# Preparing the first quad of a graph network alone, and aggregating its first layer straight from the normalised input

## Chip, core and metric

The kernel runs on one core of one Trainium2 chip. Its engines are TensorE (PE in the profile; its weight loads are PEld), VectorE (DVE), ScalarE (ACT), GpSimd (POOL) and SyncE (SP), which here only issues transfers. The metric is the device time of one execution in microseconds (us).

## What is computed

64 graphs of 128 nodes with 128 features go through four graph layers, each on the normalised and rectified input and each added to it. The change touches the first of them, a gated recurrent network of five layers l:

```python
h = jnp.maximum(_layernorm(x, axis=-1), 0.0)
# L0: A = (adj != 0)
for l in range(5):
    m = jnp.einsum('bnd,de->bne', h, weight[l])
    agg = jnp.einsum('bij,bid->bjd', A, m)
    h = _gru_cell(agg, h, w_ih, w_hh, b_ih, b_hh)
x = x + h * mask[..., None]
```

The cell is r, z = sigmoid(...), n = tanh(i_n + r * h_n), h = (1 - z) * n + z * h. The three further layers (L1 to L3) follow in the same form.

## The kernel before

**Tiling.** 16 graphs are a round (four rounds), four graphs a quad (four quads to a round). A tile of a quad is 128 x 512. The main loop has 80 steps: in every round five layers by four quads, so n = 20 * round + 4 * layer + quad. A step has two slots (2n and 2n + 1), and the function `beside(slot)` of each engine lists the work of other layers and rounds that is put there: `due(slot, ...)` says which. While round r is in its recurrent layers, the layers L1 to L3 of round r - 1 and the preparation of round r + 1 run beside it. Each engine has its own instruction queue, written out in program order; semaphores (`wait_ge`, `then_inc`) join them, so an instruction that waits holds up all that stands behind it on its engine.

**One step n.** PE makes nine products of the state (`state_product` into H, R and Z), transposes the state of the next step (`turn_h(n + 1)`), does its `beside(2n)`, makes nine products of the message (`message_product` into R, Z and I), and aggregates the next step (`aggregate(n + 1)`, the product with the 0/1 matrix `edge`). ACT copies the state's H bank (`rh`), does `beside(2n - 1)`, copies the turned state (`turned_h`, tile `hn`), does `beside(2n)`, makes the upper half of the new state (`split_new`, `h_hi`), and then the tanh of R, the tanh of Z, the upper half of the aggregate (`g_hi`) and the tanh of I. DVE does `beside(2n)`, then six operations of 128 x 512: `rh` with R, I, `g_lo` of the next step, `zh`, `hd` and the new `h`. POOL subtracts the lower half (`low_half`, `h_lo`) and then does its `beside`. All fp32 products are done as three products of upper and lower halves.

**The first layer's state.** `norm_relu` (ACT) normalises `x_in` in place, with node as partition; `power` (POOL, four small operations) gives its scale and shift from DVE's `graph_stats` and `mean_variance`. `turn_first_norm` (PE) transposes it and `first_h` (ACT) copies it, doubled, to `hx`, feature as partition. In layer 0 `turn_h` transposes `hx` back to node as partition and `turned_h` copies it to `hn` for the aggregate. `split_first` (DVE) and `first_low_half` (POOL) make its halves.

**Start of the program.** x of all 16 graphs is loaded in two transfers, then eight weights, then the adjacency. All four quads are normalised and turned before the first step; the recurrent weights are turned on PE, copied by DVE, and `fold(0)` makes the first layer's message weight. `fold(1)` to `fold(4)` stand in slots 1 to 4. `shares` (DVE) stands in slot 7, the bias rows in slot 9.

## Time and profile before

| | |
|---|---|
| runs of the kernel before | 735.26, 735.71 and 737.56 us, median 735.71 us |
| the profiled execution's own time | 734.84 us |
| its span | 733.0 us |
| PE, DVE, ACT, POOL busy | 684.8 (93%), 564.6 (77%), 541.5 (74%), 300.4 us (41%) |
| mean granted PE clock | 0.994 of full |

The span is the stretch from the first to the last instruction; 1.84 us of the execution's own time lie around it. Busy shares are averages over stages with different limits: the first 22 us hold little PE work, and after that PE, DVE and the chains between ACT and POOL take turns at setting the pace.

### The profile page before, as it was taken

Reading aid. Unit: us, or ns where it says so; the run is one execution under the profiler, and the core shown is the slowest. Engines: PE = TensorE matmul, PEld = TensorE weight load, DVE = VectorE, ACT = ScalarE, POOL = GpSimd, SP = SyncE. Lnnn points to the kernel's source line nnn. Section 1 sums busy time; section 2 is a strip of 40 time slices with the busy share of each in tenths; the row PEclk is TensorE's granted clock in tenths of the full one; section 3 lists DMA queues with packets and bytes.
Section 4 is the critical chain, followed back from the end, with each engine's and each line's share of the span. In section 5 each row is a group of like instructions: output and inputs, shape, how many; then the busy total and the mean of one; then the engine's idle time right before and its main releaser. Section 6 shows DMA issues by size and latency. Waiting matters only on the chain.

```text
span 733.0 us, 12659 instructions
## 1 busy us (share of the span) xinstructions
PE 684.8 (93%) x4226; PEld 587.3 (80%) x4226; DVE 564.6 (77%) x1362; ACT 541.5 (74%) x1167; POOL 300.4 (41%) x427
## 2 busy tenths in 40 slices
PE   3999899989999989989999999989999998989986
PEld 2787788879888779878978868879878887978766
DVE  4689986888978886789988886798886786787334
ACT  5577788668788878667878978657888768647653
POOL 4322435464335443573244534573334225642412
PEclk9999999999999999999999999999999999999999
DMA  6520011200000020410000020110000000110001
GB/s 162 126 80 1 2 30 32 58 1 4 6 4 1 1 61 2 130 44 2 5 7 1 2 61 1 59 59 2 6 6 1 1 1 1 58 58 5 9 1 58
DMA packets 47624, 21.10 MB, mean 29 GB/s; under 512 B 9032, under 2 KB 47560, under 8 KB 47560
## 3 DMA queue, kind: packets, MB, share of 16 engines
q1 hardware_dynamic: 47560, 20.29, 10.3%
q8 instruction: 35, 0.57, 0.3%
q14 instruction: 29, 0.24, 0.1%
HBM read 15.27 MB, written 4.19 MB: 27 GB/s over the span
## 4 chain that ended last, share of the span: by engine, by line
PE 55%; DVE 19%; ACT 14%; issue 6%; POOL 4%; DMA 1%; DVEq 0%; SPq 0%; POOLq 0%; ACTq 0%
PE bank L404 9%; PE bank L406 9%; PE bank L405 9%; PE bank L399 6%; DVE rh L1353 3%; PE bank L390 3%; ACT x_in L704 2%; ACT xn L704 2%; DVE bank L1356 2%; PE bank L592 2%; PE bank L604 2%; PE bank L607 2%; POOL rstd L945 2%; ACT rh L901 2%; PE bank L555 2%
## 5 line engine op out<-in xcount | busy, mean ns | idle before, releaser
L961 POOL TENSOR_TENSOR h_lo<-h,h_hi 128x512 fp32r<-128x512 f32 x64 | 82.6, 1291 | 243.2 <-ACT h_hi L876 243.2
L1353 DVE SCALAR_TENSOR_TENSOR rh<-bank,rh 128x512 f32<-128x512 f32 x80 | 55.0, 688 | 87.0 <-ACT bank L909 86.9
L404 PE MATMUL bank<-h_hi,whh_hi 128*128 128x512 f32 x240 | 105.8, 441 | 12.9 <-DVE rh L1353 11.9
L404 PE MATMUL bank<-g_hi,wc_hi 128*128 128x512 f32 x240 | 102.6, 427 | 0.0
L406 PE MATMUL bank<-h_lo,whh_hi 128*128 128x512 f32 x240 | 95.0, 396 | 0.0
L405 PE MATMUL bank<-h_hi,whh_lo 128*128 128x512 f32 x240 | 94.5, 394 | 0.0
L406 PE MATMUL bank<-g_lo,wc_hi 128*128 128x512 f32 x240 | 94.4, 393 | 0.0
L405 PE MATMUL bank<-g_hi,wc_lo 128*128 128x512 f32 x240 | 93.7, 391 | 0.0
L399 PEld LDWEIGHTS bank<-edge,hn 128*128 128x128 f32 x640 | 83.6, 191 | 8.4 <-DVE edge L1061 2.0
L915 ACT ACTIVATE bank<-bank,bih 128x512 f32<-128x512 f32 x80 | 52.9, 661 | 45.2 <-DVE bank L1356 45.1
L399 PE MATMUL bank<-edge,hn 128*128 128x128 f32 x640 | 84.3, 274 | 1.6 <-DVE edge L1061 1.6
L704 ACT ACTIVATE xn<-x_res,shift,rstd 128x128 f32<-128x128 f32 x128 | 55.6, 487 | 34.0 <-POOL shift L947 34.0
L942 POOL TENSOR_TENSOR var_eps<-mv,eps_ln 128x4 f32<-128x4 f32 (+1 forms) x64 | 18.9, 295 | 141.2 <-DVE mv L1053 127.8
L404 PEld LDWEIGHTS bank<-h_hi,whh_hi 128*128 128x128 f32 x240 | 45.4, 189 | 29.6 <-DVE rh L1353 21.9
L880 ACT ACTIVATE g_hi<-bank 128x512 fp32r<-128x512 f32 x80 | 47.9, 599 | 28.4 <-PE bank L399 28.1
L872 ACT ACTIVATE hn<-bank 128x512 f32<-128x512 f32 x80 | 47.6, 596 | 22.6 <-PE bank L390 22.5
L1346 DVE TENSOR_TENSOR g_lo<-bank,g_hi 128x512 fp32r<-128x512 f32 x80 | 54.8, 685 | 11.5 <-ACT g_hi L880 11.3
L945 POOL TENSOR_TENSOR rstd<-var_eps,neg_half 128x4 f32<-128x4 f32 (+1 forms) x64 | 60.6, 947 | 5.0
L901 ACT ACTIVATE rh<-bank,bhh 128x512 f32<-128x512 f32 x80 | 54.7, 684 | 8.8 <-PE bank L406 8.6
L1342 DVE SCALAR_TENSOR_TENSOR h<-zh,hd 128x512 f32<-128x512 f32 x80 | 57.1, 714 | 2.8
L1356 DVE SCALAR_TENSOR_TENSOR bank<-rh,bank 128x512 f32<-128x512 f32 x80 | 55.7, 696 | 2.7
L911 ACT ACTIVATE gz<-bank,brz 128x512 f32<-128x512 f32 x80 | 55.1, 688 | 0.3
(168 smaller groups left out, 1668.1 us busy)
## 6 DMA issues: line engine op xcount, KB each, us to landing
x_in<-in_x SPq DMA_DIRECT2D x8, 512.0 KB, 5.4
adj_in<-in_adj SPq DMA_DIRECT2D x8, 512.0 KB, 5.0
x_res<-in_x SPq DMA_DIRECT2D x16, 256.0 KB, 2.8
out_x<-x_res SPq DMA_DIRECT2D x16, 256.0 KB, 2.3
xz<-x_res SPq DMA_DIRECT2D x16, 50.0 KB
w_sb<-in_L_gnn_W SPq DMA_DIRECT2D x1, 640.0 KB, 5.2
w_sb<-in_L_gnn_W SPq DMA_DIRECT2D x5, 128.0 KB, 5.1
rows<-in_adj SPq DMA_DIRECT2D x32, 0.6 KB
```

Of the source, the lines that this page charges most:

```text
L399: last = nc.tensor.matmul(TG[:, j * 128:(j + 1) * 128], hn[:, j, :], edge[:, q * QUAD + j, :], start=True, stop=True)
L404: nc.tensor.matmul(dst[:], w_hi, m_hi, start=start, stop=False)
L405: nc.tensor.matmul(dst[:], w_lo, m_hi, start=False, stop=False)
L406: return nc.tensor.matmul(dst[:], w_hi, m_lo, start=False, stop=stop)
L704: last = nc.scalar.activation(dst[:, b, :], src[:, b, :], ACT.Relu, bias=shift[i][:, b:b + 1], scale=rstd[i][:, b:b + 1])
L901: nc.scalar.activation(rh[:], H_BANK[:], ACT.Identity, bias=bhh[:, 2:3]).then_inc(sem["hb_ready"], 1)
L911: nc.scalar.activation(gz[n % 2][:], Z_BANK[:], ACT.Tanh, bias=brz[:, 1:2], scale=0.5).then_inc(sem["z_ready"], 1)
L945: nc.gpsimd.tensor_tensor(rstd[i][0:p, c], var_eps[i][0:p, c], neg_half[0:p, c], ALU.pow).then_inc(sem[f"ln{L}_pow"], 1)
L961: nc.gpsimd.tensor_tensor(h_lo[q][:], h[q][:], h_hi[q][:].bitcast(f32), ALU.subtract).then_inc(sem["h_lo_new"], 1)
L1342: nc.vector.scalar_tensor_tensor(h[q][:], zh[:], 0.5, hd[:], ALU.mult, ALU.subtract).then_inc(sem["h_new"], 1)
L1353: nc.vector.scalar_tensor_tensor(rh[:], R_BANK[:], 1.0, rh[:], ALU.add, ALU.mult).then_inc(sem["rh_ready"], 1)
L1356: nc.vector.scalar_tensor_tensor(I_BANK[:], rh[:], 0.5, I_BANK[:], ALU.mult, ALU.add).then_inc(sem["pre_ready"], 1)
```

## The change

Three things are done at once.

- **Loads.** The first quad's x is loaded in a transfer of its own, then the three weights that the fold needs, then the second quad's x, two biases, the first quad's adjacency, and only then the rest. After the start, x of the next round is loaded after the first layer's four aggregates of the present one, since these now read `x_in`; in SP's queue this load stands behind the first `load_zone`, ahead of the other three.
- **Start.** Quad 0 is prepared alone. Quads 1 to 3 follow in pieces: their norms ahead of and within step 0, their turning, splitting and edges in slots 0 to 4. `fold(1)` to `fold(4)` move from slots 1 to 4 to slots 4 to 7. The three weights that the fold doesn't need are turned after the first aggregate.
- **First layer's aggregate.** In layer 0 of every round `turn_h` and `turned_h` fall away; `aggregate` takes `x_in` as it lies. As `x_in` isn't doubled, the first layer's folded weight isn't halved.

```diff
+        def turns(n):
+            return n // STEPS * SPLITS + n % STEPS - QUADS + 1
...
-        N_EARLY, N_LATE = 8, 13
+        FOLD_FROM = 4
+        N_FOLD, N_EARLY, N_LATE = 3, 5, 13
...
-            load_x(0)
+            def load_first(dst, src, graphs, loaded):
+                sp.dma_start(dst[:, graphs], src[graphs].rearrange("b n d -> n b d")).then_inc(sem[loaded], 16)
+            load_first(x_in, x, cols(0), "x_first")
+            w = sem["fold_weights_loaded"]
+            sp.dma_start(wih_nat[:], w_ih.rearrange("(g c) e -> c g e", g=3)).then_inc(w, 16)
+            sp.dma_start(conv_nat[:], conv_w.rearrange("l d e -> d l e")).then_inc(w, 16)
+            sp.dma_start(whh_nat[:], w_hh.rearrange("(g c) e -> c g e", g=3)).then_inc(w, 16)
+            load_first(x_in, x, cols(1), "x_second")
...
-            sp.dma_start(conv_nat[:], conv_w.rearrange("l d e -> d l e")).then_inc(w, 16)
-            sp.dma_start(wih_nat[:], w_ih.rearrange("(g c) e -> c g e", g=3)).then_inc(w, 16)
-            sp.dma_start(whh_nat[:], w_hh.rearrange("(g c) e -> c g e", g=3)).then_inc(w, 16)
...
+            load_first(adj_in, adj, cols(0), "adj_first")
...
-            load_adjacency(0)
+            for q in (2, 3):
+                load_first(x_in, x, cols(q), "x_loaded")
+            load_first(adj_in, adj, cols(1), "adj_loaded")
+            load_first(adj_in, adj, slice(HALF, RG), "adj_loaded")
...
-                    for q in range(QUADS):
+                    load_zone(r - 1, 0)
+                if r + 1 < ROUNDS:
+                    sp.wait_ge(sem["ln0_turned"], r * QUADS + QUADS)
+                    sp.wait_ge(sem["g_made"], r * STEPS + QUADS)
+                    load_x(r + 1)
+                if r:
+                    for q in range(1, QUADS):
...
-                    if r == 0:
-                        sp.wait_ge(sem["ln0_turned"], QUADS)
-                        load_x(1)
...
-                if r + 2 < ROUNDS:
-                    sp.wait_ge(sem["ln0_turned"], (r + 1) * QUADS + QUADS)
-                    load_x(r + 2)
...
+                    if r == 0:
+                        pe.wait_ge(sem["adj_first"], 16)
...
             def turn_h(n):
...
-                r, layer, q = n // STEPS, n % STEPS // QUADS, n % QUADS
-                if layer == 0:
-                    pe.wait_ge(sem["hx_ready"], r * QUADS + q + 1)
-                    src = hx[q]
-                else:
-                    pe.wait_ge(sem["h_new"], n - QUADS + 1)
-                    src = h[q]
-                if n:
-                    pe.wait_ge(sem["g_lo_ready"], n)
-                for j in range(QUAD):
-                    last = nc.tensor.transpose(TG[:, j * 128:(j + 1) * 128], src[:, j * 128:(j + 1) * 128], ident[:])
+                if n % STEPS < QUADS:
+                    return
+                pe.wait_ge(sem["h_new"], n - QUADS + 1)
+                pe.wait_ge(sem["g_lo_ready"], n)
+                for j in range(QUAD):
+                    last = nc.tensor.transpose(TG[:, j * 128:(j + 1) * 128], h[n % QUADS][:, j * 128:(j + 1) * 128], ident[:])
...
             def aggregate(n):
...
-                pe.wait_ge(sem["hn_ready"], n + 1)
-                for j in range(QUAD):
-                    last = nc.tensor.matmul(TG[:, j * 128:(j + 1) * 128], hn[:, j, :], edge[:, q * QUAD + j, :],
+                    pe.wait_ge(sem["ln0_xn"], r * QUADS + q + 1)
+                    if n:
+                        pe.wait_ge(sem["g_lo_ready"], n)
+                else:
+                    pe.wait_ge(sem["hn_ready"], turns(n))
+                for j in range(QUAD):
+                    last = nc.tensor.matmul(TG[:, j * 128:(j + 1) * 128],
+                                            hn[:, j, :] if layer else x_in[:, q * QUAD + j, :], edge[:, q * QUAD + j, :],
...
-            pe.wait_ge(sem["weights_loaded"], 16 * N_EARLY)
+            pe.wait_ge(sem["fold_weights_loaded"], 16 * N_FOLD)
...
-            for i in range(3):
-                nc.tensor.transpose(bank[3][:, i * 128:(i + 1) * 128], whh_nat[:, i, :], ident[:])
...
-            for q in range(QUADS):
-                turn_first_norm(0, q)
+            for i in range(3):
+                last = nc.tensor.transpose(bank[3][:, i * 128:(i + 1) * 128], whh_nat[:, i, :], ident[:])
+            last.then_inc(sem["w_turned"], 1)
+            turn_first_norm(0, 0)
...
             def fold(l):
...
-                elif l < 3:
+                elif l == 1:
+                    pe.wait_ge(sem["hx_ready"], 3)
+                elif l == 2:
...
+            def turn_other_weights():
+                pe.wait_ge(sem["weights_loaded"], 16 * N_EARLY)
...
             def beside(slot):
-                if 1 <= slot < LAYERS:
-                    fold(slot)
+                if slot in (1, 3):
+                    turn_first_norm(0, 2 + slot // 2)
+                if FOLD_FROM <= slot < FOLD_FROM + LAYERS - 1:
+                    fold(slot - FOLD_FROM + 1)
...
+            turn_first_norm(0, 1)
...
+            turn_other_weights()
...
+                else:
+                    pe.wait_ge(sem["w_turned_read"], 2)
...
-            for q in range(QUADS):
-                norm_relu(0, 0, q, x_in, x_in)
-            for q in range(QUADS):
-                first_h(0, q)
+            norm_relu(0, 0, 0, x_in, x_in)
+            first_h(0, 0)
+            norm_relu(0, 0, 1, x_in, x_in)
...
-            folded_hi(0)
...
             def beside(slot):
-                if 1 <= slot < LAYERS:
-                    folded_hi(slot)
+                if slot in (1, 3):
+                    first_h(0, 2 + slot // 2)
+                if slot == 0:
+                    norm_relu(0, 0, 3, x_in, x_in)
+                if FOLD_FROM <= slot < FOLD_FROM + LAYERS - 1:
+                    folded_hi(slot - FOLD_FROM + 1)
...
             def turned_h(n):
-                act.wait_ge(sem["h_turned"], n + 1)
+                if n % STEPS < QUADS:
+                    return
+                act.wait_ge(sem["h_turned"], turns(n))
...
+            folded_hi(0)
+            first_h(0, 1)
...
+            norm_relu(0, 0, 2, x_in, x_in)
...
             def beside(slot):
+                if slot == 0:
+                    power(0, 0, 3)
+                if slot in (0, 2, 4):
+                    first_low_half(0, slot // 2 + 1)
...
-            for q in range(QUADS):
-                power(0, 0, q)
-            for q in range(QUADS):
-                first_low_half(0, q)
+            power(0, 0, 0)
+            power(0, 0, 1)
+            first_low_half(0, 0)
+            power(0, 0, 2)
...
             def edges(r, q):
-                if q == 0:
+                if r == 0 and q == 0:
+                    dve.wait_ge(sem["adj_first"], 16)
+                elif q == 0 or (r == 0 and q == 1):
...
-            dve.wait_ge(sem["x_loaded"], 32)
-            for q in range(QUADS):
-                graph_stats(0, q, x_in)
-                mean_variance(0, 0, q)
-            dve.wait_ge(sem["weights_loaded"], 16 * N_EARLY)
...
+            dve.wait_ge(sem["x_first"], 16)
+            graph_stats(0, 0, x_in)
+            mean_variance(0, 0, 0)
+            dve.wait_ge(sem["x_second"], 16)
+            graph_stats(0, 1, x_in)
+            mean_variance(0, 0, 1)
...
+            nc.vector.tensor_copy(convT[:, 0, :], bank[4][:, 0:128]).then_inc(sem["w_turned_read"], 1)
+            nc.vector.tensor_scalar(convT[:, 1:4, :], quad(bank[4])[:, 1:4, :], 0.5, None, ALU.mult)
...
-            nc.vector.tensor_scalar(convT[:, 0:4, :], quad(bank[4]), 0.5, None, ALU.mult)
...
+            split_first(0, 0)
+            edges(0, 0)
+            dve.wait_ge(sem["weights_loaded"], 16 * N_EARLY)
...
-            for q in range(QUADS):
-                split_first(0, q)
-            edges(0, 0)
...
+            dve.wait_ge(sem["w_turned"], 2)
...
+            dve.wait_ge(sem["x_loaded"], 32)
+            graph_stats(0, 2, x_in)
+            mean_variance(0, 0, 2)
...
             def beside(slot):
...
+                    split_first(0, slot // 2 + 1)
+                if slot == 0:
+                    graph_stats(0, 3, x_in)
+                    mean_variance(0, 0, 3)
+                if slot in (0, 2, 4):
...
-                if 1 <= slot < LAYERS:
-                    folded_lo(slot)
+                if FOLD_FROM <= slot < FOLD_FROM + LAYERS - 1:
+                    folded_lo(slot - FOLD_FROM + 1)
```

The names in the following rows are the tiles written and read; `bank` is a bank of the accumulator.

ACT's queue in step 0, before:

```order
L901 ACTIVATE rh<-bank,bhh 128x512
L872 ACTIVATE hn<-bank 128x512
L909 ACTIVATE bank<-bank,brz 128x512
L911 ACTIVATE gz<-bank,brz 128x512
L880 ACTIVATE g_hi<-bank 128x512
L915 ACTIVATE bank<-bank,bih 128x512
```

and now:

```order
L935 ACTIVATE rh<-bank,bhh 128x512
L732 ACTIVATE x_in<-x_in,shift,rstd 128x128 x4
L943 ACTIVATE bank<-bank,brz 128x512
L945 ACTIVATE gz<-bank,brz 128x512
L911 ACTIVATE g_hi<-bank 128x512
L949 ACTIVATE bank<-bank,bih 128x512
```

The copy of the turned state is gone, and the norm of quad 3 stands between the copy of H and the tanh of R.

DVE's queue just ahead of the first step's `g_lo`, before:

```order
L1149 SCALAR_TENSOR_TENSOR whh_lo<-bank,whh_hi 128x384
L1152 TENSOR_REDUCE fmax<-fw 128x1
L1110 CAST h_hi<-hx 128x512 x4
L1061 TENSOR_SCALAR edge<-adj_in 128x512
L1159 TENSOR_TENSOR wc_lo<-bank,wc_hi 128x384
L1346 TENSOR_TENSOR g_lo<-bank,g_hi 128x512
```

and now:

```order
L1195 TENSOR_TENSOR wc_lo<-bank,wc_hi 128x384
L1200 TENSOR_SCALAR adjT<-bank 128x128
L1201 COPY w3T<-bank 128x128
L1202 TENSOR_SCALAR half_mask_all<-bank 128x64
L1203 COPY mask_all<-bank 128x64
L1083 BN_STATS stats<-x_in 128x6 x4
L1091 BN_AGGR mv<-stats 128x2 x4
L1395 TENSOR_TENSOR g_lo<-bank,g_hi 128x512
```

Four copies of weights and the statistics of quad 2 now stand between the fold and the first `g_lo`; the four casts of `hx` have become one, further ahead, and three in slots 0, 2 and 4.

PE's queue in step 21 (round 1, layer 0), from the last state product to the first message product, before:

```order
L406 MATMUL bank<-h_lo,whh_hi 128x512
L390 MATMUL bank<-ident,hx 128x128 x4
L456 MATMUL bank<-ident,h 128x128 x4
L469 MATMUL bank<-ident,xn 128x128 x4
L477 MATMUL bank<-adjT,xn 128x128 x4
L404 MATMUL bank<-g_hi,wc_hi 128x512
```

and now:

```order
L423 MATMUL bank<-h_lo,whh_hi 128x512
L478 MATMUL bank<-ident,h 128x128 x4
L491 MATMUL bank<-ident,xn 128x128 x4
L499 MATMUL bank<-adjT,xn 128x128 x4
L421 MATMUL bank<-g_hi,wc_hi 128x512
```

The four transposes of `hx` are gone, and nothing else has moved.

## Rows read from the trace of the kernel before

**Rows 1.** The page's chain that ended last, by engine.

```profile
PE 55%; DVE 19%; ACT 14%; issue 6%; POOL 4%; DMA 1%; DVEq 0%; SPq 0%; POOLq 0%; ACTq 0%
```

**Rows 2.** Timeline of SP's start: start us, us, queue, line, transfer, count.

```profile
0.72 1.06 SPq L262 DMA_DIRECT2D x_in<-in_x  x2
...
4.10 0.61 SPq L284 DMA_DIRECT2D adjTI<-in_L_gnn_w_hh  x1
```

**Rows 3.** Transfers: issues, KB each, median us to landing (first 8 us; then page).

```profile
x_in<-in_x SPq DMA_DIRECT2D x2, 512.0 KB, 4.8
...
x_res<-in_x SPq DMA_DIRECT2D x16, 256.0 KB, 2.8
```

**Rows 4.** Timeline, 6 to 23 us: start us, us, engine, instruction, count [idle before].

```profile
6.67 0.87 DVE L1045 BATCH_NORM_STATS2 stats<-x_in 128x6 f32<-128x128 f32 x4 [6.67 <-DMA x_in<-in_x]
...
8.22 0.20 POOL L942 TENSOR_TENSOR var_eps<-mv,eps_ln 128x4 f32<-128x4 f32 x1 [6.55 <-DVE mv L1053]
...
9.76 0.20 POOL L947 TENSOR_TENSOR shift<-neg_mean,rstd 128x4 f32<-128x4 f32 x1
...
9.99 6.65 ACT L704 ACTIVATE x_in<-x_in,shift,rstd 128x128 f32<-128x128 f32 x16 [7.99 <-POOL shift L947]
...
10.57 0.87 PE L419 MATMUL bank<-ident,adjTI 128*128 128x128 f32 x3 [10.57 <-DMA fw<-in_L_gnn_fusion_w]
...
13.70 0.56 DVE L1140 COPY adjT<-bank 128x384 f32<-128x384 f32 x1 [1.54 <-PE bank L426]
...
17.15 0.91 DVE L1110 CAST h_hi<-hx 128x512 fp32r<-128x512 f32 x2 [0.65 <-ACT hx L713]
...
17.66 5.76 POOL L955 TENSOR_TENSOR h_lo<-hx,h_hi 128x512 fp32r<-128x512 f32 x4 [2.70 <-DVE h_hi L1110]
...
20.81 1.48 DVE L1061 TENSOR_SCALAR edge<-adj_in 128x512 f32<-128x512 f32 x1
```

**Rows 5.** Pieces of the chain in steps 0 and 1: start us, us.

```profile
28.11 0.89 PE bank L399 x8
29.00 0.65 PE bank L438 x2
...
31.72 0.44 PE bank L390 x4
```

**Rows 6.** Timeline of DVE: rh of steps 0, 3 and 4, and shares' first.

```profile
27.52 0.69 DVE L1353 SCALAR_TENSOR_TENSOR rh<-bank,rh 128x512 f32<-128x512 f32 x1 [2.33 <-ACT bank L909]
...
47.10 0.69 DVE L1353 SCALAR_TENSOR_TENSOR rh<-bank,rh 128x512 f32<-128x512 f32 x1 [1.31 <-ACT bank L909]
...
51.15 0.32 DVE L1168 TENSOR_REDUCE gmask<-ident 100x4 f32<-100x100 f32 x1
...
53.83 0.69 DVE L1353 SCALAR_TENSOR_TENSOR rh<-bank,rh 128x512 f32<-128x512 f32 x1
```

**Rows 7.** Groups by line: busy us, mean ns | idle before, releaser.

```profile
L961 POOL TENSOR_TENSOR h_lo<-h,h_hi 128x512 fp32r<-128x512 f32 x64 | 82.6, 1291 | 243.2 <-ACT h_hi L876 243.2
...
L872 ACT ACTIVATE hn<-bank 128x512 f32<-128x512 f32 x80 | 47.6, 596 | 22.6 <-PE bank L390 22.5
...
L390 PE MATMUL bank<-ident,hx 128*128 128x128 f32 x64 | 10.0, 281 | 0.0
```

**Rows 8.** Timelines of ACT and DVE in steps 20 to 22.

```profile
158.08 0.88 ACT L704 ACTIVATE xn<-x_res,shift,rstd 128x128 f32<-128x128 f32 x2 [1.25 <-POOL shift L947]
159.61 0.69 DVE L1353 SCALAR_TENSOR_TENSOR rh<-bank,rh 128x512 f32<-128x512 f32 x1 [2.11 <-ACT bank L909]
...
179.97 0.69 DVE L1353 SCALAR_TENSOR_TENSOR rh<-bank,rh 128x512 f32<-128x512 f32 x1 [1.41 <-ACT bank L909]
```

**Rows 9.** Busy by window: us, PE, PEld, DVE, ACT, POOL, PEclk, DMA, GB/s.

```profile
14.00:17.00 3.00, 1.15 (x8) 0.91 (x6) 2.50 (x9) 2.99 (x8) 0.88 (x2) 1.00 0.06 2
19.00:21.00 2.00, 1.74 (x6) 0.88 (x4) 2.00 (x3) 0.96 (x3) 2.00 (x3) 0.50 0.03 1
159.60:189.40 29.80, 29.75 (x206) 26.89 (x205) 27.24 (x59) 24.88 (x49) 9.48 (x13) 1.00 0.02 5
```

More of the change, by code:

```diff
@@ L441, in _ @@
             fold(0)
+            def turn_other_weights():
+                pe.wait_ge(sem["weights_loaded"], 16 * N_EARLY)
+                nc.tensor.transpose(bank[5][:, 0:128], conv_nat[:, 4, :], ident[:])
+                nc.tensor.transpose(bank[5][:, 128:256], w3_nat[:], ident[:])
+                nc.tensor.transpose(bank[5][:, 256:256 + B], mask_nat[:], ident[0:B, 0:B]).then_inc(sem["w_turned"], 1)
             def keep_busy(r, products):
@@ L1147, in _ @@
-            nc.vector.tensor_copy(mask_all[:], bank[5][:, 256:256 + B])
+            dve.wait_ge(sem["dve_turns"], 1)
+            nc.vector.scalar_tensor_tensor(whh_lo[:], bank[3][:, 0:384].rearrange("e (g c) -> e g c", g=3), 0.5,
+                                           whh_hi[:].bitcast(f32), ALU.mult, ALU.subtract)
+            split_first(0, 0)
+            edges(0, 0)
+            dve.wait_ge(sem["weights_loaded"], 16 * N_EARLY)
+            nc.vector.tensor_tensor(brz2[:], bih[:, 0:2], bhh[:, 0:2], ALU.add).then_inc(sem["dve_turns"], 1)
```

23 lines of the change are left out of this document (8 added, 15 removed).

## The prediction

> **What bounds the kernel now.** I read the chain of waits first: PE holds 55% of it and DVE 19% [rows 1], so taking work from PE looks like time won. Then the timelines, stage by stage, to see where PE is really last. Three stages matter. At the start DVE, POOL, ACT and PE work one after the other on all four quads, and the first step's tanh product reaches DVE at 27.52 (the operation rh of step 0) [rows 6]. From there to step 3 PE never stops. From rh of step 3 at 47.10 on DVE has no pause worth the name: six operations to 51.15, then `shares`, then rh of step 4 at 53.83 [rows 6]. So whatever the start wins has to be still there at rh of step 4; behind that point the queues of both kernels hold the same work in round 0. The third stage is layer 0 of rounds 1 to 3, where the transposes and copies go; between 159.60 and 189.40 PE is busy for 29.75 of 29.80 us and DVE for 27.24 [rows 9], and which of the two is last has to be read from DVE's waits.
>
> All sums are made against the profiled execution, 734.84 us (span 733.0); the median of the runs, 735.71, lies 0.87 higher, and the gain is taken from it. About 0.3% (2.2 us) is what a measurement of this kernel can tell from no change.
>
> **The start, quad 0.** The first x load now has 256 KB. A 256 KB load lands 2.8 after its issue, the two 512 KB loads at the start did after 4.8 [rows 3]; issued at 0.72 [rows 2] it lands between 3.5 and 5.5. I take 4.0, nearer to the row of its own size. Statistics and their joining took from 6.67 to just ahead of POOL's first operation at 8.22, POOL's four operations from there to 9.96, and ACT's sixteen norms 6.65, 1.66 for a quad [rows 4]: 4.0 + 1.55 + 1.74 + 1.66 = 9.0 for the norm of quad 0.
>
> The weights: the third of the three that the fold needs was issued at 4.10 and now follows one x load instead of two, at some 3.6 [rows 2]; it lands 2.8 to 4.8 later, 6.4 to 8.4. I take 6.5, as only 0.75 MB stand ahead of it, where 1.5 MB did. PE turned fourteen pieces between 10.57 and 13.70 [rows 4], 0.22 each; ten now go first: 6.5 + 2.2 = 8.7. DVE's copies and splits of weights ran from 13.70 to 16.5 (the casts' start less their wait) [rows 4]; five of the nine stay ahead, some 2.2 of the 2.8: 10.9. One cast follows (0.91 for two [rows 4]): 11.4. Then the edges of quad 0. They took 1.48 while POOL subtracted [rows 4]; now POOL begins to subtract just as they start. I take 0.42, since of the pair of casts at 17.15 the second started just ahead of POOL's subtraction at 17.66 and the pair took 0.91 all the same [rows 4]; bound 1.5. Edges at 11.8.
>
> The Trainium skill (SBUF — State Buffer, "Who interferes with whom") says that VectorE and GpSimd share one pair of ports, which whoever starts first holds for its whole instruction. By that rule the edges start first and keep 0.42, and the trace's pair of casts agrees; by the 1.48 of the other row the sum below would be some 0.3 us worse, as the turning of quad 1 ends late as well.
>
> **The start, quad 1 and the first aggregate.** The second x load follows the weights: issued at 4.2, landed at 7.0. Statistics, POOL, norm (behind quad 0's copy on ACT) end at 8.5, 10.3 and 12.0; PE turns it by 12.7 and aggregates quad 0 by 13.6 (0.89 [rows 5]). Three weights follow on PE, 0.66, to 14.3. DVE copies them (the rest of the nine, with hops 0.8), then does the statistics of quad 2, 1.4, then g_lo, 0.65: 17.15. The x of quads 2 and 3 is issued by 9 and has 6 us to land, against the 4.8 of [rows 3]; the adjacency has more. So the first message products could start at 17.2. They don't set the end, though.
>
> **What is late next.** DVE then casts quad 1 and does the statistics of quad 3 (0.45 + 1.4, to 19.0), POOL needs 1.9 with its hop (20.9), ACT 1.66 (22.6), and this norm stands in ACT's queue ahead of the tanh of R of step 0. With a tanh of 0.6 rh of step 0 starts at 23.25, against 27.52: **4.3 earlier**. The third quad's norm hides ahead of it (its POOL part ends at 18.7, so ACT is done by 20.4).
>
> Steps 0 to 3 then have to hold this. A step's own ring is DVE's six operations (47.10 to 51.15 [rows 6], 4.0 with small waits) and two ACT passes, upper half and tanh, at 0.6 each [rows 7]: 5.2, so rh of step 1 at 28.4. In steps 1 and 2 POOL subtracts the old state's half (1.29 [rows 7]) ahead of the new quad's, and PE's next state products wait for the second of the two. Step 0's state is new at 27.2 and its upper half made at 27.8, so step 2's products begin at 30.4; nine take 2.07 (29.65 to 31.72) and a fold 0.65 [rows 5], to 33.1, and three ACT passes (the fold's copy, upper half, tanh) bring rh of step 2 at 34.9. Step 1's upper half was made at 34.3, so step 3's products begin at 36.9; with a transposition more (0.44 [rows 5]; its copy hides behind the fold) and three ACT passes again, rh of step 3 is at 41.9. Before, it was 47.10: 5.2 earlier. The folds now stand in slots 4 to 7, and the last one's DVE part (0.55, the size of the copy at 13.70 [rows 4]) and a g_lo that waits for the last aggregate (0.5, an estimate) fall just ahead of `shares`, which with its waits takes 2.68 (51.15 to 53.83 [rows 6]): 41.9 + 4.0 + 1.05 + 2.68 = 49.6 against 53.83. That leaves **4.2**, which DVE's unbroken queue carries on.
>
> **Rounds 1 to 3.** Twelve groups of four transposes go (0.44 each on PE, 5.3 in all) and twelve ACT copies (0.6 each [rows 7], 7.2 in all). I cost them at nothing. DVE's waits here end with others: the 2.11 ahead of 159.61 with ACT's tanh, which stood behind a norm that waited for POOL; the 1.41 ahead of 179.97 in the same manner [rows 8]. POOL in turn waits for DVE. In neither ring is there a transpose or a copy of the state. Bounds: 0 to 2 x 0.44 per round, the two groups of the four that lie within 159.60 to 189.40.
>
> **SP.** The load of the next x moves behind the first aggregates, with three small zone loads behind it. It has from slot 5 to slot 13, four steps of some 6.5 us ((47.10 - 27.52) / 3), for two loads of 4.8. If that cover were gone, the zone's norms would wait for it.
>
> **The sum.** 734.84 - 4.2 = 730.6 profiled, or 735.71 - 4.2 = 731.5.
>
> **Rivals.**
> - *PE was the bound in rounds 1 to 3 after all.* For it: the chain of waits runs through PE there, at 29.75 busy of 29.80. Against it: DVE's waits above. It gives 3 x 0.88 = 2.6 more: 728.9. Chance 0.12.
> - *The start gives half.* The weights land at 8.4 instead of 6.5 and everything from DVE's copies on moves with them; for it, one landing row of the start is 4.8. Against it, the bytes ahead are halved. 4.2 - 1.9 = 2.3, or with the edges slowed as well 2.0: 733.5. Chance 0.18; half of it lies within 0.3%.
> - *The slow clock moves into the steps.* Before, PE was busy for 1.15 of 3 us from 14 to 17, and from 19 to 21 the granted clock was 0.50, 1.2 instead of 2.4 GHz [rows 9], at a time when nothing hung on PE. Now PE has stretches with little work up to rh of step 0. If the low level falls into steps 1 to 3, a step's 18 products and its aggregate (2 x 2.07 + 0.89) cost 5.0 more, less some 1.2 that PE waits there anyway: 3.8 a step. One such step leaves 0.4 (735.3, chance 0.07). Two make the kernel slower, 735.71 - 4.2 + 7.6 = 739.1 (chance 0.05); beyond 6.4 us of late PE work it is slower by more than 0.3%. Against it: the low stretch of before was short, and I expect the sparsest stretch of PE, around 21 to 24, to be followed by work that waits for POOL and DVE.
> - In a sentence by itself: the Trainium skill (TensorE: Matmul & The Clock Gate, "HAM oscillation") says that gaps in TensorE's work put it back to the slow clock, so that the next work begins slowly; the trace agrees in kind [rows 9], and where it would bite here is this rival.
>
> **How the numbers follow.** My case, 731.5, gets 0.58; its own range is 730.0 to 733.0. Faster by over 0.3% (under 733.5): 0.57 of it, the first rival's 0.12 and half of the second, 0.78 together, of which I keep 0.77; slower by over 0.3%: 0.05; between: 0.18. The range takes in the first rival's and the second's times and ends between the second and the one slow step: 728.8 to 735.0. That leaves out the slow steps and a little on the near side, under 2 in 10.
>
> **What would show it.** Right: rh of step 0 near 23.3, with ACT's wait ahead of its tanh ended by POOL's shift of quad 3; rh of step 4 near 49.6; in rounds 1 to 3 the same 2.11 and 1.41 ahead of rh, and the stretch between them no shorter than now. Wrong: a gain that grows by 0.4 to 0.9 in each later round; weights turned only after 10; a granted clock of 0.50 between 25 and 42; rh of step 4 later than 52.

## The result, and the profile after

The changed kernel takes 731.57 us (median of six runs, 731.04 to 732.76) beside 735.45 for the kernel before in the same session (734.25 to 737.56). The ratio is 0.9956, with a 95% interval of 0.9945 to 0.9967: 3.9 us less by the medians, more than the 0.3% that can be told from no change. The profiled execution took 732.70 us, with a span of 730.9 against 733.0, so the two profiles differ by only 2.1. Why the medians differ by more is a question that the experiments had to answer.

The page of the changed kernel, busy times and the chain that ended last, to be set beside [rows 1]:

```profile
PE 682.3 (93%) x4162; PEld 581.3 (80%) x4162; DVE 562.9 (77%) x1363; ACT 533.2 (73%) x1151; POOL 301.1 (41%) x427
PE 46%; DVE 23%; ACT 14%; issue 8%; POOL 8%; DMA 1%; SPq 0%; DVEq 0%; POOLq 0%; ACTq 0%
```

PE lost 9 points of the chain, DVE and POOL won 4 each. A chain of waits names one way back through work that is nearly tied, so that is no gain of 9%.

The timeline of DVE, the same four places as [rows 6] (start us, us, engine, line, instruction, in brackets the idle time before and what ended it):

```profile
25.01 0.69 DVE L1402 SCALAR_TENSOR_TENSOR rh<-bank,rh 128x512 f32<-128x512 f32 x1 [3.97 <-ACT bank L943]
...
44.06 0.69 DVE L1402 SCALAR_TENSOR_TENSOR rh<-bank,rh 128x512 f32<-128x512 f32 x1 [0.58 <-ACT bank L943]
...
48.97 0.32 DVE L1212 TENSOR_REDUCE gmask<-ident 100x4 f32<-100x100 f32 x1
...
51.66 0.69 DVE L1402 SCALAR_TENSOR_TENSOR rh<-bank,rh 128x512 f32<-128x512 f32 x1
```

Here rh of step 0 is 2.51 earlier than before, of step 3 3.04, of step 4 2.17; 2.1 is what the span lost. Behind that point nothing more comes: rh of steps 20, 40 and 60 are 2.24, 2.19 and 2.18 earlier. So the gain is made in the start and carried. Now the start, to be set beside [rows 4], with the fold's two products (10.37, used at after_again) and ACT's queue ahead of the first tanh:

```profile
7.15 0.87 PE L436 MATMUL bank<-ident,adjTI 128*128 128x128 f32 x3 [7.15 <-DMA adjTI<-in_L_gnn_w_hh]
...
8.17 0.87 DVE L1083 BATCH_NORM_STATS2 stats<-x_in 128x6 f32<-128x128 f32 x4 [3.09 <-DMA x_in<-in_x]
...
10.37 1.65 PE L454 MATMUL bank<-adjT 128*128 128x384 f32 x2
...
12.08 0.42 DVE L1101 TENSOR_SCALAR edge<-adj_in 128x512 f32<-128x512 f32 x1
12.24 1.39 POOL L989 TENSOR_TENSOR h_lo<-hx,h_hi 128x512 fp32r<-128x512 f32 x1 [0.88 <-DVE h_hi L1150]
12.41 1.23 DVE L1188 TENSOR_TENSOR brz<-bih,bhh 128x2 f32<-128x2 f32 x1
...
13.10 1.12 PE L379 MATMUL bank<-ident,x_in 128*128 128x128 f32 x4 [1.09 <-ACT x_in L732]
...
14.01 1.92 PE L415 MATMUL bank<-edge,x_in 128*128 128x128 f32 x8
...
20.61 1.65 ACT L732 ACTIVATE x_in<-x_in,shift,rstd 128x128 f32<-128x128 f32 x4 [4.05 <-POOL shift L981]
22.16 0.66 ACT L935 ACTIVATE rh<-bank,bhh 128x512 f32<-128x512 f32 x1
22.73 1.63 ACT L732 ACTIVATE x_in<-x_in,shift,rstd 128x128 f32<-128x128 f32 x4
24.27 0.63 ACT L943 ACTIVATE bank<-bank,brz 128x512 f32<-128x512 f32 x1
```

The reader is to see four things. The edges kept their 0.42, but the next DVE operation, a sum of 128 x 2 numbers, took 1.23 while POOL subtracted; the same sum took 0.13 in e2 below, with POOL at small work. The second x landed at 8.2 and not at 7.0. The four transposes and the aggregate's eight products took 1.12 and 1.92, against 0.44 and 0.89 in the chain of [rows 5]; later in this same profile, at 22.3 and 21.3, the same groups take 0.66 and 1.05. And the tanh of R (24.27) stands at the end of an unbroken queue on ACT, norm of quad 2, copy, norm of quad 3, that began with POOL's shift of quad 2.

### The profile page after: what moved, and what is told of

It is laid out like the page before. It is cut to its first block, busy times and chain, and to the rows that moved or that the text cites. A ratio compares the mean times of both kernels' runs of the same rounds, so it can differ in the third digit from the quotient of the medians.

```text
span 730.9 us, 12517 instructions
## 1 busy us (share of the span) xinstructions
PE 682.3 (93%) x4162; PEld 581.3 (80%) x4162; DVE 562.9 (77%) x1363; ACT 533.2 (73%) x1151; POOL 301.1 (41%) x427
## 4 chain that ended last, share of the span: by engine, by line
PE 46%; DVE 23%; ACT 14%; issue 8%; POOL 8%; DMA 1%; SPq 0%; DVEq 0%; POOLq 0%; ACTq 0%
PE bank L421 8%; PE bank L423 8%; PE bank L422 8%; PE bank L415 5%; DVE rh L1402 4%; ACT x_in L732 2%; POOL rstd L979 2%; DVE g_lo L1395 2%; DVE zh L1378 2%; PE bank L402 2%; DVE hd L1386 2%; PE bank L614 2%; PE bank L626 2%; PE bank L629 2%; DVE bank L1405 2%
## 5 line engine op out<-in xcount | busy, mean ns | idle before, releaser
L415 PEld LDWEIGHTS bank<-edge,hn 128*128 128x128 f32 x512 | 66.9, 191 | 5.2
L415 PE MATMUL bank<-edge,hn 128*128 128x128 f32 x512 | 67.3, 274 | 0.0
L1386 DVE SCALAR_TENSOR_TENSOR hd<-gz,bank 128x512 f32<-128x512 f32 x80 | 54.2, 678 | 0.1
```

What stands on the lines that cost most here:

```text
L415: last = nc.tensor.matmul(TG[:, j * 128:(j + 1) * 128], hn[:, j, :] if layer else x_in[:, q * QUAD + j, :], edge[:, q * QUAD + j, :], star ...
L1386: nc.vector.scalar_tensor_tensor(hd[:], gz[n % 2][:], -1.0, I_BANK[:], ALU.add, ALU.mult).then_inc(sem["hd_ready"], 1)
```

## Experiments

All were profiled, and all but one timed in six to twelve runs beside the kernel before. Its median differs between sessions (735.5 to 736.8, once 734.2), so ratios are compared.

**e1: the transposes back in rounds 1 to 3.**

```diff
 def turn_h(n):
-    if n % STEPS < QUADS:
+    if n < QUADS:
         return
...
-    hn[:, j, :] if layer else x_in[:, q * QUAD + j, :]
+    hn[:, j, :] if n >= QUADS else x_in[:, q * QUAD + j, :]
```

> The changed kernel with the transposes of the doubled state and their ACT copies put back in layer 0 of rounds 1 to 3 (twelve of each; the start stays changed). Theory of the prediction: these were hidden, so the time stays that of the changed kernel, 731.6 within 0.6, and from rh of step 20 to rh of step 23 it is 29.8 us as in both kernels. Rival, PE was last in these rounds: 0.88 more in each, 734.2, and the stretch grows to 30.7.

Measured: 732.01 us, ratio 0.9944 [0.9927, 0.9961]; the rival, 2.6 us above the changed kernel's 0.9956, would have been about 0.999. The rows of DVE in round 1 and the busy times of the stretch (columns as in [rows 9]), first of the changed kernel, then of e1, answer to [rows 8, 9]:

```profile
157.37 0.69 DVE L1402 SCALAR_TENSOR_TENSOR rh<-bank,rh 128x512 f32<-128x512 f32 x1 [2.12 <-ACT bank L943]
...
177.72 0.69 DVE L1402 SCALAR_TENSOR_TENSOR rh<-bank,rh 128x512 f32<-128x512 f32 x1 [1.41 <-ACT bank L943]
...
187.16 0.68 DVE L1402 SCALAR_TENSOR_TENSOR rh<-bank,rh 128x512 f32<-128x512 f32 x1
...
157.30:187.20 29.90, 29.33 (x198) 25.93 (x197) 27.29 (x60) 24.05 (x47) 9.62 (x13) 1.00 0.14 40
```

```profile
157.23 0.69 DVE L1409 SCALAR_TENSOR_TENSOR rh<-bank,rh 128x512 f32<-128x512 f32 x1 [2.11 <-ACT bank L950]
...
177.59 0.69 DVE L1409 SCALAR_TENSOR_TENSOR rh<-bank,rh 128x512 f32<-128x512 f32 x1 [1.41 <-ACT bank L950]
...
187.03 0.68 DVE L1409 SCALAR_TENSOR_TENSOR rh<-bank,rh 128x512 f32<-128x512 f32 x1
...
157.30:187.20 29.90, 29.84 (x206) 26.98 (x205) 27.36 (x60) 24.98 (x49) 9.66 (x14) 1.00 0.14 40
```

Two groups of transposes fill PE from 29.33 to 29.84 of 29.90 us, the same two waits of DVE stand, and the stretch is 29.8 either way. In round 2 it is 29.8 in both as well; in round 3 it is 29.8 in the changed kernel and 28.7 in e1, which gives the 1.1 back by rh of step 64. It is nowhere the 30.7 of the rival. A PE that is busy for over 99% of a stretch was not its bound.

**e2: the aggregates alone, with the loads and the start of before** (but the next x loaded behind the aggregates, which they need).

```diff
 def aggregate(n):
-    pe.wait_ge(sem["hn_ready"], n + 1)
+    if layer == 0: pe.wait_ge(sem["ln0_xn"], r * QUADS + q + 1)
...
-    hn[:, j, :]
+    hn[:, j, :] if layer else x_in[:, q * QUAD + j, :]
```

> The kernel before with the aggregates of layer 0 taken from the normed input alone (and the x load behind them, which this needs); loads and start as before. Theory: rounds 1 to 3 give nothing, and in round 0 at most the transposes and the copy ahead of the first aggregate, 0.44 + 0.6, are saved: 734.5 to 735.5. Rival: the aggregates are worth half or more of the gain of 3.9: 733.5 or less.

Measured: 734.50 us, ratio 0.9974 [0.9962, 0.9985], 1.9 us less than before. The time lies at the edge of what was expected, the gain is more. In its profile, though, the start is no better (rh of steps 0 and 4 at 28.74 and 54.20, against 27.52 and 53.83 in [rows 6]). The low clock is one reason: g_lo of step 0 starts at 24.26, against 24.17 before, but then the granted clock is 0.50 from 24 to 26 and 0.68 from 26 to 28, where before has 1.00, and the first tanh waits for PE's product (ACT's timeline):

```profile
27.98 0.66 ACT L915 ACTIVATE bank<-bank,brz 128x512 f32<-128x512 f32 x1 [2.71 <-PE bank L410]
```

Before, this tanh starts at 26.76. So what the prediction's third rival has for steps 1 to 3 happened in step 0 of this execution, and what the aggregates give there can't be read from it. From rh of step 9 to rh of step 10 it takes 5.90 where before takes 6.87, and 0.34 is won between rh of steps 27 and 28. The 0.97 belongs to a stretch of low granted clock, shown at e6, that this execution doesn't have, though PE waits 2.26 there too. The twelve runs lie at 733.2 to 735.1, while twelve of the seventeen of before timed beside them lie at 736.0 to 738.4 and five at 734.1 to 735.5. So by the runs it is the longer executions of before that are missing here; of those there is no profile, so where the rest of the 1.9 lies stays open. No run has the new start without the new aggregates, so how the 3.9 divides between the two in round 0 isn't shown.

**e3: the norm of quad 3 behind the tanhs of step 0** (ACT).

```diff
-    if slot == 0:
-        norm_relu(0, 0, 3, x_in, x_in)
...
     nc.scalar.activation(I_BANK[:], I_BANK[:], ACT.Tanh, bias=bih[:, 2:3])
+    if n == 0:
+        norm_relu(0, 0, 3, x_in, x_in)
```

> The changed kernel with the norm of quad 3 on ACT moved behind the three tanhs of step 0. Theory: this norm (1.63) is what the tanh of R of step 0 waits for, so that tanh starts at 22.8 instead of 24.3, rh of step 0 at 23.5 and rh of step 4 some 1.5 earlier, 730.1. Rival: what paces steps 1 to 3 is not rh of step 0 (PE's products wait for POOL's halves), rh of step 1 stays within 0.4 of where it was and the time is 731.6.

Measured: 730.11 us, ratio 0.9924 [0.9905, 0.9943]. ACT's timeline and DVE's, of e3:

```profile
20.80 0.67 ACT L933 ACTIVATE rh<-bank,bhh 128x512 f32<-128x512 f32 x1
21.37 0.64 ACT L941 ACTIVATE bank<-bank,brz 128x512 f32<-128x512 f32 x1
...
22.12 0.69 DVE L1402 SCALAR_TENSOR_TENSOR rh<-bank,rh 128x512 f32<-128x512 f32 x1 [2.43 <-ACT bank L941]
...
49.52 0.69 DVE L1402 SCALAR_TENSOR_TENSOR rh<-bank,rh 128x512 f32<-128x512 f32 x1
```

Against after_again (below), whose PE ran at the same rate in the start, rh of step 0 is 1.49 earlier, and 0.84, 0.84, 0.83, 0.83 in steps 1 to 4. So the norm was what the first tanh waited for, and 0.65 of it is given back in step 1: the norm now stands ahead of that step's copy on ACT.

**e8: the groups' masks made early** (DVE).

```diff
     if slot in (0, 2, 4):
         edges(0, slot // 2 + 1)
+    if slot == 0:
+        group_masks()   # the ten reductions of shares()
```

> The changed kernel with the ten reductions that make the groups' masks (48.97 to 50.95 on DVE) moved from the shares of step 3 into DVE's wait of 3.97 ahead of rh of step 0. Theory: DVE is last without a pause from rh of step 3 to rh of step 4 and behind it, so the whole 2.0 comes out of the time: 729.6, and rh of step 4 at 49.7. Rival: behind rh of step 3 DVE only just covers PE and ACT, and a wait for tanh or for PE's products takes the place: 731.0 or more.

Measured: 730.45 us, ratio 0.9923 [0.9906, 0.9939]. DVE's timeline of e8, rh of steps 4 and 6; in [rows 6] step 4 had no wait:

```profile
50.42 0.69 DVE L1405 SCALAR_TENSOR_TENSOR rh<-bank,rh 128x512 f32<-128x512 f32 x1 [0.48 <-ACT bank L943]
...
62.91 0.69 DVE L1405 SCALAR_TENSOR_TENSOR rh<-bank,rh 128x512 f32<-128x512 f32 x1 [0.72 <-ACT bank L943]
```

Of 2.0 us taken off DVE, 1.24 is there at rh of step 4 and 0.72 at rh of step 5 (57.66 against 58.38): ACT's tanhs come next, 0.5 to 0.7 behind. DVE's queue is last there by about a microsecond, not by two. Neither theory had the size; the interval of the ratio is wider than the difference between them.

**after_again: the changed kernel once more.**

> The changed kernel once more, unchanged, to have a second profile of it beside the other kernels on the same chip. Its first profile gained only 2.17 us by rh of step 4, its median 3.9. Theory: the steps to rh of step 4 are the same in each execution, within 0.5, and what differs is the place of the stretches with a granted clock of 0.50, of which the one between rh of steps 9 and 10 costs 0.9; 731.5 within 0.7. Rival: the landing of the first loads differs by a microsecond from one execution to the next, and rh of step 0 then moves by as much.

Measured: 731.38 us, ratio 0.9937 [0.9914, 0.9960], span 729.4. Both theories were wrong. The loads landed alike (weights at 7.08 for 7.15, second x at 8.12 for 8.17), and yet rh of step 0 is 1.40 earlier. Timelines of PE and DVE:

```profile
10.29 1.51 PE L454 MATMUL bank<-adjT 128*128 128x384 f32 x2
...
13.06 0.66 PE L379 MATMUL bank<-ident,x_in 128*128 128x128 f32 x4 [1.25 <-ACT x_in L732]
13.55 1.06 PE L415 MATMUL bank<-edge,x_in 128*128 128x128 f32 x8
...
23.61 0.69 DVE L1402 SCALAR_TENSOR_TENSOR rh<-bank,rh 128x512 f32<-128x512 f32 x1 [3.96 <-ACT bank L943]
...
50.35 0.69 DVE L1402 SCALAR_TENSOR_TENSOR rh<-bank,rh 128x512 f32<-128x512 f32 x1
```

The same two groups that took 1.12 and 1.92 in the first profile take 0.66 and 1.06 here. Everything behind them moves by 1.40 and stays so (rh of step 4 at 50.35, 3.48 earlier than before; span 3.6 shorter). Among the nine profiles that share these pieces in this order (the changed kernel's two, e1, e3, e4, e6, e8, c1 and c3) five have the short durations (after_again, e3, e4, e6, c3) and four the long ones. What PE did just ahead parts them too: the fold's two products took 1.65 in all four with the long durations, and 1.51, 1.33, 0.91, 1.17 and 1.03 in the five with the short ones; 0.91 is their time in w1, behind transposes at the full rate. So with the short durations PE had reached the full rate before its pause of 1.1 to 1.8 us and came out of it fast; with the long ones it went into a pause of 1.1 at the low rate and came out at it. Why it gets there in time in some executions only isn't shown. The first six runs of the changed kernel also lie in two groups, four at 731.0 to 731.6 and two at 732.7 to 732.8, and the first profile is of the two; that the others part by the same thing is likely, but only profiles show it.

**e4: the fold's weights loaded from ACT's queue.**

```diff
-    sp.dma_start(wih_nat[:], ...), sp.dma_start(conv_nat[:], ...), sp.dma_start(whh_nat[:], ...)
+    act.dma_start(wih_nat[:], ...), act.dma_start(conv_nat[:], ...), act.dma_start(whh_nat[:], ...)
```

> The changed kernel with the three loads of the fold weights issued from ACT's queue, beside the x loads on SP's, instead of between them. Theory: weights and second x land about 1 us earlier (6.0 and 7.0), the turned weights reach DVE at 8.5 instead of 9.5, and g_lo of step 0, the norm of quad 3 and rh of step 0 follow by 0.7 to 1.0; 730.7. Rival: the bytes and not the order of issue set the landing, or the load of ACT's queue comes later, and rh of step 0 stays at 25.0: 731.6.

Measured: 731.18 us, ratio 0.9935 [0.9912, 0.9957], the time of after_again. The timeline of DVE and PE:

```profile
5.61 0.87 DVE L1083 BATCH_NORM_STATS2 stats<-x_in 128x6 f32<-128x128 f32 x4
...
7.59 0.88 PE L432 MATMUL bank<-ident,adjTI 128*128 128x128 f32 x3 [7.59 <-DMA adjTI<-in_L_gnn_w_hh]
...
23.42 0.69 DVE L1402 SCALAR_TENSOR_TENSOR rh<-bank,rh 128x512 f32<-128x512 f32 x1 [3.96 <-ACT bank L943]
```

The second x was there by 5.6, 2.5 earlier; the first came at 4.3, 0.6 later, and the weights, though issued by 2.4 instead of 2.8, landed at 7.6, half a microsecond later. The rival was right in its reason: what is in flight together shares the time, and issuing earlier moved the landing from one transfer to another. Neither shifted rh of step 0 by more than 0.2.

**e6: PE kept at work in its waits.**

```diff
     state_product(H_BANK, 2, q, True)
+    if n in (1, 9):
+        fill_in(5 if n == 1 else 10)   # products into a free bank
...
     state_product(Z_BANK, 1, q)
+    if n == 0:
+        fill_in(3)
...
     beside(2 * n + 1)
+    if n == 0:
+        fill_in(5)
```

> The changed kernel with 13 products of no use (128x384, into a free bank) on PE in the waits of steps 0 and 1 and 10 in PE's wait of 2.25 for rh of step 9. Theory: the granted clock stays at 1.0 at both places; the first stretch (26.2 to 29.6) cost nothing, since the tanh of R of step 1 stood behind the upper half of the new state on ACT, so rh of step 1 stays 5.4 behind rh of step 0; the second cost 0.9, so from rh of step 9 to rh of step 10 it is 5.9 instead of 6.8; 731.0. Rival: the low clock in step 1 is what took half of the start's gain in the profile, rh of step 4 comes 1.5 to 2 earlier and the time is 729.5.

Measured: 731.21 us, ratio 0.9940 [0.9918, 0.9963]: no change against after_again. The windows (columns as in [rows 9]) of the changed kernel's first profile and of e6:

```profile
14.00:16.00 2.00, 2.00 (x12) 1.95 (x10) 0.37 (x1) 0.63 (x2) 0.00 (x0) 1.00 0.16 25
26.00:28.00 2.00, 2.00 (x6) 1.56 (x6) 2.00 (x4) 1.53 (x3) 0.00 (x0) 0.55 0.27 77
84.00:86.00 2.00, 2.00 (x6) 1.57 (x7) 2.00 (x4) 1.47 (x3) 1.15 (x1) 0.56 0.00 0
```

```profile
26.00:28.00 2.00, 2.00 (x11) 1.59 (x9) 1.97 (x4) 1.24 (x3) 0.00 (x0) 1.00 0.34 93
84.00:86.00 2.00, 2.00 (x12) 1.66 (x11) 1.97 (x5) 1.87 (x4) 1.04 (x1) 1.00 0.00 0
```

The seventh number is the granted clock: 0.55 and 0.56, near the lower of the two levels (1.2 of 2.4 GHz), become 1.00, and six instructions in 2 us become eleven or twelve. (The window from 14 to 16 is read at w1.) The stretch of step 1 is worth nothing: rh of step 1 comes 5.25 behind rh of step 0 here and 5.25 in after_again, which has the low clock at 25.2 to 28.6. The other one costs time: from rh of step 9 to that of step 10 it is 5.89 here and 6.77 in the first profile. That the products kept the clock up is likely but not shown by this pair, as e4, without them, also took 5.89 at a clock of 1.00. Of the ten profiles in which PE waits 2.25 to 2.27 for rh of step 9, eight have the low clock behind it (both of the kernel before among them) and two don't (e2, e4); of the four in which products of no use cut this wait to 0.84 to 1.45 (c1, c2, c3, e6) none has it. From rh of step 9 to rh of step 11 the eight take 12.94 to 13.38 and the other six 12.29 or 12.30, so the stretch costs 0.65 to 1.1. As before has it too (13.26 and 13.38, against 13.17 and 12.95 in the changed kernel), little of what the change gives lies here. But the ten products cost 0.7 in step 9 (8.71 from rh of step 8, against 8.01), because they were put one step early: the wait of 2.25 for rh of step 9 stands in step 10's work, not in step 9's. The two cancel.

**c1: what seemed worth something, together** (the misplaced products in step 9 too).

```diff
+    # DVE, ahead of the wait for the second x: the ten reductions of shares()
...
+    # POOL, steps 1 and 2: first_low_half(0, n + 1), then low_half(n - 1)
...
+    # ACT, step 0: norm of quad 3 behind the tanhs
+    # ACT, steps 1 to 3: split_new(n - 1) behind the tanhs
...
+    if n == 9:
+        fill_in(10)
```

> A version meant to be better than both: the changed kernel with the norm of quad 3 behind the tanhs of step 0, the groups' masks made in DVE's wait for the second x (5.0 to 8.2) instead of in the shares, POOL's lower half of the next quad ahead of that of the new state in steps 1 and 2, ACT's upper half of the new state behind the tanhs in steps 1 to 3, and 10 products of no use on PE in its wait in step 9. Theory: 2.3 for the norm and 2.0 for the masks add up, and the ring of steps 1 to 3 loses some 0.7 a step for the upper half, until PE's own 5.9 a step is the bound: rh of step 4 at 46 to 47.5, 727 or less. Rival: the gains meet the same wait (PE's products, or DVE behind rh of step 3) and do not add: 729.5.

Measured: 729.72 us, ratio 0.9913 [0.9892, 0.9934]. The gains don't add in full: rh of step 4 is at 49.00, with PE slow in the start (rh of step 0 at 23.54, where c3 below has 22.41) and 0.7 lost behind it to the products in step 9.

**w1: PE at work from 2 us on.**

```diff
+    for _ in range(18):
+        nc.tensor.matmul(TG[:, 0:128], ident[:], ident[:], start=True, stop=True)
     pe.wait_ge(sem["fold_weights_loaded"], 16 * N_FOLD)
```

> The changed kernel with 18 small products of no use (128x128, identity by identity) on PE while it waits for the weights, 2 to 7 us. In four of eight profiles of this start PE's pieces from 13 us on ran at half rate (four transposes 1.11 and eight products 1.92, against 0.66 and 1.06), and rh of step 0 came at 25.0 instead of 23.6. Theory: what decides between the two is that PE comes out of a long idle stretch, so with PE at work from 2 us on the transposes are at full rate in every execution, the weights are turned some 1 us earlier (which DVE, at the statistics of quad 1, doesn't use), rh of step 0 is at 23.6 or a little earlier, and the median gains half of 1.4: 730.8, with a smaller spread. Rival: the rate from 13 us on has nothing to do with what PE did ahead of it; 731.5.

Measured: 732.38 us, ratio 0.9962 [0.9946, 0.9978]; the theory fell. PE's timeline and a window of w1:

```profile
1.73 6.66 PE L435 MATMUL bank<-ident 128*128 128x128 f32 x36 [1.73 <-POOL ident L970]
...
8.22 0.49 PE L439 MATMUL bank<-ident,adjTI 128*128 128x128 f32 x3
...
13.85 1.91 PE L415 MATMUL bank<-edge,x_in 128*128 128x128 f32 x8
...
14.00:16.00 2.00, 2.00 (x11) 1.79 (x9) 0.39 (x1) 0.79 (x2) 0.00 (x0) 0.50 0.21 29
```

The products ran until 8.2, so the turning began a microsecond late; it then ran at the full rate (0.49 for three where 0.87 was). PE idled from 11.3 to 13.2, and from 13.6 to 16.9 the granted clock was 0.50, so the aggregate took 1.91 again and rh of step 0 came at 25.07. The low stretch of step 1 is gone instead. The row also shows what the first profile couldn't: 1.91 is the eight products' time at the lower level. In the first profile they took 1.92 in a window whose clock is recorded as 1.00, so that record misses the slow rate there, and the durations have to be read.

**c2: quad 0 through its first step ahead of all of quad 1** (with the rest of c1, w1's products, and 8 in step 10).

```diff
-    turn_first_norm(0, 1)
     aggregate(0)
...
     message_product(I_BANK, 2, layer, True)
+    if n == 0:
+        turn_first_norm(0, 1)
...
-    graph_stats(0, 1, x_in)   # DVE: behind edges(0, 0) instead
```

> The version with the gains added (norms behind the tanhs, masks in DVE's wait, POOL's and ACT's halves in the other order in steps 1 to 3, useless products on PE ahead of the weights and in step 10's wait) and, in addition, quad 0 taken through its first aggregate and tanh ahead of everything of quad 1: statistics, power, norm and transposes of quad 1 come behind quad 0's copies, edges and aggregate. Theory: DVE's copies of the weights no longer stand behind the statistics of quad 1 (9.5), the first aggregate starts at 11 to 12 instead of 13.6, rh of step 0 is at 16 to 18 and rh of step 4 at 43 to 45, as the steps are then paced by PE at 5.9 and the folds: 725 to 727. Rival: the folds and POOL's halves in steps 2 and 3 hold rh of step 4 at 48 whatever the start does: 729.

Measured: 732.18 us, ratio 0.9965 [0.9951, 0.9979]. DVE's rh of steps 0, 1, 2 and 4, and PE's wait in between:

```profile
18.02 0.69 DVE L1414 SCALAR_TENSOR_TENSOR rh<-bank,rh 128x512 f32<-128x512 f32 x1 [0.52 <-ACT bank L949]
...
28.43 0.69 DVE L1414 SCALAR_TENSOR_TENSOR rh<-bank,rh 128x512 f32<-128x512 f32 x1 [2.44 <-ACT bank L949]
...
32.70 0.66 PE L379 MATMUL bank<-ident,x_in 128*128 128x128 f32 x4 [2.79 <-ACT x_in L742]
...
37.58 0.69 DVE L1414 SCALAR_TENSOR_TENSOR rh<-bank,rh 128x512 f32<-128x512 f32 x1 [0.38 <-ACT bank L949]
...
51.66 0.69 DVE L1414 SCALAR_TENSOR_TENSOR rh<-bank,rh 128x512 f32<-128x512 f32 x1
```

Step 0 is 5.6 earlier than in after_again, step 1 is 0.4 earlier and step 2 is 2.0 later. In step 1 PE waited 2.79 for the norm of quad 2, which now stood behind step 0's tanhs; then the granted clock was 0.50 to 0.64 from 24 to 28, and this time the tanh waited for PE's product (2.47). In step 2 PE waited 2.79 again, for the norm of quad 3 behind step 1's tanhs. Neither theory saw this: what is put back for the first quad's sake is waited for two steps later.

**before_again: the kernel before once more.**

> The kernel before once more, for a second profile. Its runs lie between 734.0 and 738.4 in two groups, the changed kernel's between 730.6 and 732.8. Theory: what parts the two groups is, as in the changed kernel, the rate of PE in the start, here from 17 to 25 us, and in the slower group rh of step 0 comes 1 to 3 later than 27.5. Rival: rh of step 0 and of step 4 are at 27.5 and 53.8 again and the groups part later.

Measured: 735.29 us, span 733.4. The rival was right as far as one profile goes: rh of steps 0 and 4 at 27.44 and 53.80. What parts its runs near 734 from those near 737 isn't shown, as neither profile is of the second group.

**c3: c1 with the products in the right step.**

```diff
-    if n == 9:
-        fill_in(10)
+    if n == 10:
+        fill_in(8)
```

> c1_combined with its products of no use put where they were meant: 8 of them in step 10, where PE waits for rh of step 9, instead of 10 in step 9, where PE waited for nothing long and rh of step 9 came 0.7 later (8.72 behind rh of step 8 instead of 8.02). Theory: rh of step 9 comes 8.0 behind rh of step 8, the one of step 10 5.9 behind that, and the time is 0.7 below c1_combined, some 2.4 below the changed kernel: 729.0. Rival: the two cancel as they did in e6_filled, and it stays at 729.7.

Measured: 728.57 us (728.08 to 729.74), ratio 0.9900 [0.9878, 0.9922], the lowest of all; but the interval overlaps with those of c1, e3 and e8, and this profile has the fast start that c1's lacks. DVE's rh of steps 0, 4, 9 and 10:

```profile
22.41 0.69 DVE L1413 SCALAR_TENSOR_TENSOR rh<-bank,rh 128x512 f32<-128x512 f32 x1 [2.08 <-ACT bank L948]
...
47.87 0.69 DVE L1413 SCALAR_TENSOR_TENSOR rh<-bank,rh 128x512 f32<-128x512 f32 x1
...
79.32 0.69 DVE L1413 SCALAR_TENSOR_TENSOR rh<-bank,rh 128x512 f32<-128x512 f32 x1
85.22 0.69 DVE L1413 SCALAR_TENSOR_TENSOR rh<-bank,rh 128x512 f32<-128x512 f32 x1 [0.31 <-ACT bank L948]
```

From rh of step 9 to that of step 10 it is 5.90, and step 9 pays nothing (8.01 behind step 8).

## Why the prediction was right, and where not

- **The time**: 731.5 was forecast, 731.57 measured. The forecast drew 4.2 from the median; the traces show 3.5 at rh of step 4 in after_again and 2.2 in the first profile. The rest of the 3.9 lies in how the two kernels' executions are spread about their profiles, which was not forecast. Before's own median went from 734.2 to 736.8 between sessions, so an agreement within 0.1 is luck: the number agrees better than the steps do.
- **The start, quad 0**: x was there at 3.7 (forecast 4.0) and the norm done by 8.7 (9.0). The weights landed at 7.1 to 7.2, not 6.5, within its bounds of 6.4 to 8.4, but two misses nearly cancel in that: the third weight was issued at 2.3 and not at 3.6, and took 4.8 to land and not 2.9. PE's ten pieces then took 2.4, and the copies began as they ended, at 9.5, and were done at 11.7 and not at 10.9. (DVE's statistics of quad 1, which the sum had let end before, ended at 9.5 too; in e4 they ended at 7.0, and the copies still waited for PE.) The edges took the 0.42 chosen, not 1.48. By the rule of the Trainium skill (SBUF — State Buffer, "Who interferes with whom"), whoever starts first holds the ports; the trace agrees, as the edges started at 12.08 and POOL's subtraction at 12.24. But the sum let the matter end with the edges. The next operation, the sum of the biases, started behind POOL's subtraction and paid 1.1. It delayed `folded_lo`, behind which DVE waited anyway (2.1 in the first profile, 0.8 in after_again).
- **"landed at 7.0"** is the step that failed in both profiles: the second x landed at 8.2. The 2.8 of [rows 3] was the landing of 256 KB loads issued one at a time in later rounds, and the four that before issues one behind the other at 30.6 to 35.5 took 4.3 in the median; here 5.3 passed with weights in flight (2.85 to 8.2), and e4 shows the same from the other side. Quad 1's turning began at 13.1 and not at 12.0, and the aggregate stood behind it. Only some 0.4 of that is the second x: so long had ACT waited for POOL's shift of quad 1 behind quad 0's copy, which itself ended at 10.9 to 11.0 because PE turned the late weights first. With the second x there 2.5 earlier and the weights 0.5 later (e4) quad 1's turning began at 12.9.
- **"aggregates quad 0 by 13.6 (0.89)"** was mis-sized in four of nine profiles, and by 0.2 in the others. 0.89 is a row from full rate; 1.06 or 1.92 was measured, 0.66 or 1.12 for the four transposes. That, and not the late weights of the second rival, made the first profile look like "the start gives half".
- **What is late next**: in after_again rh of step 0 came at 23.61 for 23.25. That the norm of quad 3 is the last thing ahead of the first tanh is shown by e3. What was to show it was named wrongly: ACT didn't wait for the shift of quad 3, done at 22.6, as it was at work since the shift of quad 2; but the two are within 0.1 of each other.
- **Steps 0 to 3**: the sizes held, 5.25, 6.72, 7.13 and 7.64 in after_again for 5.15, 6.5, 7.0 and 7.7, so rh of step 4 came at 50.35 for 49.6. Their mechanism held too: the products of steps 2 and 3 began as POOL's second subtraction ended, at 30.86 and 37.58 for 30.4 and 36.9.
- **"which DVE's unbroken queue carries on"** held for this change, since both kernels hold the same work there. As a statement that DVE is last it is only about 1 us deep (e8).
- **Rounds 1 to 3 at nothing**: shown by e1 and by the 29.8 us of the stretch. The rival of PE as the bound falls.
- **The slow clock in the steps**: it came, between 26 and 30, where the text said it would show the prediction wrong, and cost 0.2 at most (e6): on ACT the upper half of the new state, which waited for DVE, stood ahead of the tanh of R and ended at 29.6, and PE's last product for that tanh, at the slow rate, ended at 29.6 too. The price of 3.8 a step was for a step filled with PE work alone. The low clock that did cost lay where I had not looked: in the first aggregate (1.4) and, in both kernels alike, behind rh of step 9 (0.65 to 1.1).
- **SP**: the next x was issued at 38.33 without harm; DVE's waits for zone loads are 3.4 us in all in both kernels.

## What to carry to other kernels

An engine at 99% in a stretch is not yet its bound: look at what the engines that wait are waiting for, and the work taken from the busy one may be worth nothing. Size a transfer by a row in which as much else is in flight, and a PE group at the start by rows from the start, at both rates. Compare two executions of the same kernel before explaining a difference of a microsecond between two kernels.
